# A graph network in four layers: weights of the next layer loaded beside tile 76, edge sums as two rounded parts, carries by halves

## The edit

The next layer's weights and bias are loaded into tiles that outlive a layer: for "cv" at the end of heads_pass, for the other two by SyncE ahead of the row load of tile 76. S2 falls from 6 to 5, and the loop for further chunks takes one chunk a pass. The gathered rows are split by ScalarE and VectorE into a rounded and a remaining part, which `sel`, now float32r, multiplies. ScalarE rounds all six weight slices before the first chunk. The carries and their copies to SBUF go by halves of 384 columns. The first four fetches read their indices in place. At step 1 TensorE multiplies half of tile 0 before it transposes tile 1.

```diff
--- before.py
+++ after.py
@@
...
 UNROLL = 4
-S2 = 6
+S2 = 5
 SG = 5
...
@@
...
         g["rows"] = sb("rows", [P, S2, D])
-        heads_pass(nc, g, a, x1, agg, x2[0:N, :])
+        g["w_st"], g["w_const"] = sb("next_st", [P, KC, D]), sb("next_const", [P, 2, D])
+        heads_pass(nc, g, a, x1, agg, x2[0:N, :], (a["L2_gnn_W"], a["L2_gnn_b"], 0))
         for k, dt in (("w_hi", F32R), ("w_lo", F32R)):
             g[k] = sb("next_" + k, [P, KC, D], dt)
-        g["w_const"] = sb("next_const", [P, D])
-        conv_layer(nc, g, "cv", x2, x3[0:N, :], a["L2_gnn_W"], a["L2_gnn_b"], res=x2)
-        conv_layer(nc, g, "c3a", x3, x2[0:N, :], a["L3_gnn_W1"], a["L3_gnn_b1"])
-        conv_layer(nc, g, "c3b", x2, out, a["L3_gnn_W2"], a["L3_gnn_b2"], res=x3, last=True)
+        conv_layer(nc, g, "cv", x2, x3[0:N, :], 0, (a["L3_gnn_W1"], a["L3_gnn_b1"], 1), res=x2)
+        conv_layer(nc, g, "c3a", x3, x2[0:N, :], 1, (a["L3_gnn_W2"], a["L3_gnn_b2"], 0))
+        conv_layer(nc, g, "c3b", x2, out, 0, None, res=x3, last=True)
+def load_next(sp, g, what, done):
+    weights, bias, k = what
+    for s in range(KC):
+        sp.dma_start(g["w_st"][:, s, :], weights[s * P:(s + 1) * P, :]).then_inc(done, 16)
+    sp.dma_start(g["w_const"][:, k, :], bias.partition_broadcast(P)).then_inc(done, 16)
...
@@
-def heads_pass(nc, g, a, x1, agg, x2):
+def heads_pass(nc, g, a, x1, agg, x2, following):
...
@@
...
         halved, spread, rooted, shifted, polished = sem("halved"), sem("spread"), sem("rooted"), sem("shifted"), sem("polished")
+        next_in = sem("next_in")
         block = ctx.enter_context(nc.Block())
...
@@
...
             over_tiles(sp, step)
+            load_next(sp, g, following, next_in)
+            sp.wait_ge(next_in, 16 * (KC + 1))
...
@@
-def conv_layer(nc, g, tag, table, out, weights, bias, res=None, last=False):
+def conv_layer(nc, g, tag, table, out, turn_of, following, res=None, last=False):
@@
...
         scrap_s = sb("scrap_s", [P, 3])
-        sel, car = sb("sel", [P, S2, P]), sb("car", [P, S2, P])
+        sel, car = sb("sel", [P, S2, P], F32R), sb("car", [P, S2, P])
         sums = sb("sums", [P, S2, D])
-        ix2 = sb("ix2", [P, 2, 2], I32)
-        w_st = sb("w_st", [P, KC, D])
+        ix2 = sb("ix2", [P, 2], I32)
+        w_st = g["w_st"]
         ix = sb("ix", [P, UNROLL], I32)
...
@@
...
         root, rstd, shift = sb("root", [P, 2, 1]), sb("rstd", [P, 2, 1]), sb("shift", [P, 2, 1])
-        w_hi, w_lo, const = g["w_hi"], g["w_lo"], g["w_const"]
+        w_hi, w_lo, const = g["w_hi"], g["w_lo"], g["w_const"][:, turn_of, :]
         turned_ps = ctx.enter_context(nc.psum_tensor(f"{tag}_turned_ps", [P, 8, P], F32))
...
@@
...
         arrived = [sem(f"arrived{j}") for j in range(S2)]
-        w_in = [sem(f"w_in{s}") for s in range(KC)]
-        c_in, w_rounded, w_split = sem("c_in"), sem("w_rounded"), sem("w_split")
+        next_in, w_rounded, w_split = sem("next_in"), sem("w_rounded"), sem("w_split")
+        rows_high, rows_split = sem("rows_high"), sem("rows_split")
         r_copied, r_in, r_ready, r_added, r_kept, r_put = (sem("r_copied"), sem("r_in"), sem("r_ready"), sem("r_added"),
                                                            sem("r_kept"), sem("r_put"))
+        r_high, r_split = sem("r_high"), sem("r_split")
+        high_of = [hi[:, b, :, :].rearrange("p s c -> p (s c)") for b in range(2)]
+        low_of = [lo[:, b, :, :].rearrange("p s c -> p (s c)") for b in range(2)]
         block = ctx.enter_context(nc.Block())
-        def rest_pairs(eng, body):
+        def rest_chunks(eng, body):
...
             with eng.If(total > S2 * P):
-                with eng.Fori(0, (NC - S2) // 2) as r:
-                    with eng.If(total > r * (2 * P) + S2 * P):
+                with eng.Fori(0, NC - S2) as r:
+                    with eng.If(total > r * P + S2 * P):
                         body(r)
...
         def _(sp):
-            for s in range(KC):
-                sp.dma_start(w_st[:, s, :], weights[s * P:(s + 1) * P, :]).then_inc(w_in[s], 16)
-            sp.dma_start(g["w_const"][:, :], bias.partition_broadcast(P)).then_inc(c_in, 16)
...
                     return
+                if following is not None and isinstance(t, int) and t == NT // UNROLL * UNROLL:
+                    sp.wait_ge(w_split, KC)
+                    load_next(sp, g, following, next_in)
                 if at_least(t, UNROLL):
...
@@
...
             over_tiles(sp, step)
+            if following is not None:
+                sp.wait_ge(next_in, 16 * (KC + 1))
...
@@
...
             for c in range(S2):
-                pool.wait_ge(kept, c + 1)
+                pool.wait_ge(kept, 2 * c + 2)
                 put_sum(g["put2_i"][:, c:c + 1], c, put)
...
             def rest(r):
-                nc.gpsimd.tensor_copy(ix2[:, 0, :], g["src2_i"][:, bass.ds(r * 2 + S2, 2)]).then_inc(r_copied, 1)
-                nc.gpsimd.tensor_copy(ix2[:, 1, :], g["put2_i"][:, bass.ds(r * 2 + S2, 2)]).then_inc(r_copied, 1)
+                nc.gpsimd.tensor_copy(ix2[:, 0:1], g["src2_i"][:, bass.ds(r + S2, 1)]).then_inc(r_copied, 1)
+                nc.gpsimd.tensor_copy(ix2[:, 1:2], g["put2_i"][:, bass.ds(r + S2, 1)]).then_inc(r_copied, 1)
                 pool.wait_ge(r_copied, r * 2 + 2)
                 take_wait(nc, g, scrap_s[:, 0:1])
-                for j in range(2):
-                    source(ix2[:, 0, j:j + 1], rows[:, j, :], r_in)
-                for j in range(2):
-                    pool.wait_ge(r_kept, r * 2 + (j + 1))
-                    take_wait(nc, g, scrap_s[:, j + 1:j + 2])
-                    put_sum(ix2[:, 1, j:j + 1], (S2 - 2) + j, r_put)
-                pool.wait_ge(r_put, r * 32 + 32)
-            rest_pairs(pool, rest)
+                source(ix2[:, 0:1], rows[:, 0, :], r_in)
+                pool.wait_ge(r_kept, r * 2 + 2)
+                take_wait(nc, g, scrap_s[:, 1:2])
+                put_sum(ix2[:, 1:2], S2 - 1, r_put)
+                pool.wait_ge(r_put, r * 16 + 16)
+            rest_chunks(pool, rest)
             def fetch(t, slot, turn):
-                if at_least(t, UNROLL):
-                    pool.wait_ge(built, t - UNROLL + 1)
+                if not at_least(t, UNROLL):
+                    nc.gpsimd.indirect_dma_start(more[:, slot, :], None, table, bass.IndirectOffsetOnAxis(ap=g["one_i"][:, t:t + 1], axis=0),
+                                                 bounds_check=2 * N - 1, oob_is_err=False).then_inc(more_in[slot], 16)
+                    return
+                pool.wait_ge(built, t - UNROLL + 1)
                 nc.gpsimd.tensor_copy(ix[:, slot:slot + 1], g["one_i"][:, bass.ds(t, 1)]).then_inc(indexed, 1)
-                pool.wait_ge(indexed, t + 1)
+                pool.wait_ge(indexed, t - (UNROLL - 1))
                 take_wait(nc, g, scrap_p[:, 0:1])
...
@@
...
                                 ALU.is_le, ALU.mult).then_inc(done, 1)
+            def split_w(s):
+                dve.wait_ge(w_rounded, s + 1)
+                v.tensor_tensor(g["w_lo"][:, s, :], w_st[:, s, :], g["w_hi"][:, s, :].bitcast(F32), ALU.subtract).then_inc(w_split, 1)
+            def rows_low(slot, b, done):
+                v.tensor_tensor(low_of[b], rows[:, slot, :], high_of[b].bitcast(F32), ALU.subtract).then_inc(done, 1)
             for c in range(S2):
                 pick(slice(c, c + 1), c, ready)
-            for s in range(KC):
-                dve.wait_ge(w_rounded, s + 1)
-                v.tensor_tensor(g["w_lo"][:, s, :], w_st[:, s, :], g["w_hi"][:, s, :].bitcast(F32), ALU.subtract).then_inc(w_split, 1)
+            split_w(0)
+            for c in range(S2):
+                dve.wait_ge(rows_high, c + 1)
+                if c >= 2:
+                    dve.wait_ge(added, 2 * (c - 2) + 2)
+                rows_low(c, c % 2, rows_split)
+                split_w(c + 1)
             def rest(r):
-                dve.wait_ge(r_in, r * 32 + 32)
-                for j in range(2):
-                    pick(bass.ds(r * 2 + (S2 + j), 1), j, r_ready)
-            rest_pairs(dve, rest)
-            dve.wait_ge(c_in, 16)
+                dve.wait_ge(r_in, r * 16 + 16)
+                pick(bass.ds(r + S2, 1), 0, r_ready)
+                dve.wait_ge(r_high, r + 1)
+                rows_low(0, 0, r_split)
+            rest_chunks(dve, rest)
...
@@
...
                 y3, p3 = ys.rearrange("p (a f) -> p a f", a=2), prods[s2][:, :, 0:HALF]
-                c3 = const[:, :].rearrange("p (a f) -> p a f", a=2)
+                c3 = const.rearrange("p (a f) -> p a f", a=2)
                 dve.wait_ge(multiplied, t + 1)
...
@@
...
         def _(act):
-            def keep(j, b, done):
-                nc.scalar.activation(sums[:, j, :].rearrange("p (a f) -> p a f", a=2), prods[b][:, :, 0:HALF], ACT.Copy).then_inc(done, 1)
-            def round_(s):
-                act.wait_ge(w_in[s], 16)
+            def keep(j, b, half, done):
```

(90 more changed lines are left out.)

## The computation

```python
def gcn_conv(x, W, b, src, dst, n_nodes):
    h = x @ W
    deg = segment_sum(ones_like(dst), dst)
    dinv = where(deg > 0, rsqrt(deg), 0.0)
    norm = dinv[src] * dinv[dst]
    msgs = h[src] * norm[:, None]
    return segment_sum(msgs, dst) + b

x = layernorm(x + conv_L2(x))                          # "cv"
h = relu(gcn_conv(x, W1, b1, src, dst, n))             # "c3a"
x = layernorm(x + gcn_conv(h, W2, b2, src, dst, n))    # "c3b"
```

## Where the time went without the edit

| what | value |
|---|---|
| median of 3 runs | 3779.89 us (3779.47 to 3781.56) |
| profiled execution | 3778.99 us, its span 3777.3 us |
| granted TensorE clock, mean | 0.964 |
| TensorE matmul busy | 3500.6 us (93%) |
| VectorE busy | 2435.7 us (64%) |
| ScalarE busy | 1453.9 us (38%) |
| GpSimd busy | 1142.3 us (30%) |

### One profiled run, no edit

The page is one execution under the profiler, slowest core; times in us unless marked ns, Lnnn a source line. Parts: engine busy times, 40 slices in busy tenths (PEclk is TensorE's granted clock), DMA queues, the critical chain, the costliest instruction groups (busy, mean ns, idle before and its releaser), DMA issues. The chain is left out here.

```text
span 3777.3 us, 63814 instructions
## 1 busy us (share of the span) xinstructions
PE 3500.6 (93%) x20657; PEld 3312.2 (88%) x20657; DVE 2435.7 (64%) x4799; ACT 1453.9 (38%) x1968; POOL 1142.3 (30%) x1621
## 2 busy tenths in 40 slices
PE   7999999999999798179996999996999998899999
PEld 6999999999999455059996999996999997899999
DVE  4978888248534598358884777774444443677777
ACT  3333343222222355036663444443333333344443
POOL 6550211324522200448883212212221221222121
PEclk9999999999999899589998999998999999999999
DMA  4888999768864698236663333333333333455554
GB/s 121 284 261 275 273 294 298 241 206 256 254 207 153 192 307 280 91 121 221 218 214 129 128 127 124 129 130 130 120 129 126 125 130 142 137 184 186 182 182 145
DMA packets 358542, 703.74 MB, mean 186 GB/s; under 512 B 85061, under 2 KB 177954, under 8 KB 358410
## 3 DMA queue, kind: packets, MB, share of 16 engines
q1 hardware_dynamic: 243194, 472.36, 40.0%
q10 hardware_dynamic: 70160, 155.79, 10.8%
q0 software_dynamic: 45056, 73.90, 6.8%
HBM read 430.14 MB, written 378.00 MB: 214 GB/s over the span
## 5 line engine op out<-in xcount | busy, mean ns | idle before, releaser
L741 DVE TENSOR_TENSOR fr_lo<-fr_ins,fr_hi 128x768 fp32r<-128x768 f32 x158 | 152.0, 962 | 197.4 <-ACT fr_hi L1176 194.2
L2464 DVE SCALAR_TENSOR_TENSOR c3a_y<-c3a_prod,dinv,next_const 128x768 f32<-128x768 f32 x79 | 80.4, 1017 | 288.9 <-PE c3a_prod L2622 288.9
L1318 PE MATMUL fr_prod<-fr_w_hi,fr_hi 128*128 128x396 f32 x948 | 258.9, 354 | 7.6 <-DVE fr_lo L741 7.2
L1318 PE MATMUL fr_prod<-fr_wu_hi,fr_hi 128*128 128x396 f32 x948 | 253.9, 349 | 0.0
L1318 PE MATMUL fr_prod<-fr_w_lo,fr_hi 128*128 128x396 f32 x948 | 250.8, 346 | 0.0
L1318 PE MATMUL fr_prod<-fr_w_hi,fr_lo 128*128 128x396 f32 x948 | 250.0, 345 | 0.0
L2622 PE MATMUL c3a_prod<-next_w_hi,c3a_hi 128*128 128x384 f32 x948 | 248.9, 344 | 0.0
L2622 PE MATMUL c3b_prod<-next_w_hi,c3b_hi 128*128 128x384 f32 x948 | 248.9, 344 | 0.0
L2622 PE MATMUL cv_prod<-next_w_hi,cv_hi 128*128 128x384 f32 x948 | 248.7, 344 | 0.0
L1318 PE MATMUL fr_prod<-fr_wu_lo,fr_hi 128*128 128x396 f32 x948 | 248.6, 343 | 0.0
L1318 PE MATMUL fr_prod<-fr_wu_hi,fr_lo 128*128 128x396 f32 x948 | 248.2, 343 | 0.0
(11 more groups left out here) (598 smaller groups left out, 9018.2 us busy)
## 6 DMA issues: line engine op xcount, KB each, us to landing
x<-fr_zrow SPq DMA_DIRECT2D x156, 384.0 KB
x<-up_x_o ACTq DMA_DIRECT2D x78, 396.5 KB, 4.0
h<-fr_outs SPq DMA_DIRECT2D x78, 396.0 KB, 3.3
u<-fr_outs SPq DMA_DIRECT2D x78, 396.0 KB, 2.9
up_ut<-u SPq DMA_DIRECT2D x78, 396.0 KB, 4.7
agg<-fr_zrow SPq DMA_DIRECT2D x78, 390.0 KB
turned_x<-fr_ins SPq DMA_DIRECT2D x79, 384.0 KB
fr_ins<-turned_x SPq DMA_DIRECT2D x79, 384.0 KB, 4.6
```

The lines of the kernel that those rows point to most:

```text
L741: v.tensor_tensor(lo[:, s2, :, :], whole, hi[:, s2, :, :].bitcast(F32), ALU.subtract).then_inc(split_done, 1)
L1318: made = nc.tensor.matmul(prods[s2][:, bank, 0:c1 - c0], l[:, s2, s, :], w[:, s, c0:c1], start=(s == 0 and i == 0), stop=(s == KC - 1 and ...
L2464: v.scalar_tensor_tensor(y3, p3, g["dinv"][:, bass.ds(t, 1)], c3, ALU.mult, ALU.add).then_inc(prod_read, 1)
```

## Measured

Change in run time: -0.2%.

The changed kernel took 3773.47 us (median of 20 runs, 3766.46 to 3777.61), the kernel before 3780.03 us (20 runs). The ratio is 0.998, with a 95% interval of 0.9974 to 0.9986. So the kernel is faster, by 6.6 us, and not by the 18 us of the forecast, whose range ended at 3772.

What follows compares the result with a forecast made beforehand. TensorE sets the pace inside a convolution, so only the three layer starts gain: 6.3 us a layer, 19 us for three, against 1 us for competing weights and c3b's row loads. Predicted 3762 us, range 3748 to 3772.

Steps and rivals of the forecast that it cites:

- Without the weight transfers the rows should come earlier: Start of cv: with no weights loading beside the first gather, the first copy of a sum starts near 2008, 3 us sooner.
- A chunk step: Layer start: four steps instead of five, not shorter, about 2.9 us each; in cv the last copy starts near 2020, 4 us sooner.
- Reading the first fetch's indices in place: Layer start, at the first fetch: dropping the index copy and its wait gives about 0.8 us more.
- Multiplying half of tile 0 before tile 1 is transposed: Layer start: the first multiplication can start after the split, near 2630.8 instead of 2632.79; 1.5 us of that counted.
- The rival by which the edges fill a sixth chunk: Layer starts: over 640 edges give every layer a serial loop pass, about 17 us each, 3812 us; chance of slower 0.03.
- Loading the next weights beside the last tiles: Layer end: weights compete with the last tiles' transfers; 1 us set against the gain for this and c3b's row loads.

## Review

### Why the forecast missed: the gather did not land sooner

The main cause: at the start of a convolution, what SyncE issues ahead of the gather sets when the first edge rows land. The change took the weights away from there, and SyncE's next instructions, the row loads of the first four tiles (1.5 MB, twice that in c3b), moved into their place. In cv the first rows landed 7.8 us after their issue, against 7.5 us before. With those row loads held back until the gathered rows were there, and nothing else altered, they landed after 4.2 us and the kernel took 3763.33 us, beside 3781.78 us of the kernel before on the same chip, a ratio of 0.9949. With 1.5 MB of weights loaded in their stead the landing was 7.2 us again and the time 3770.77 us beside 3783.03, a ratio of 0.9977. In c3b, with its 3 MB, the landing was 7.5 us, no longer than in cv; how it depends on the bytes was not tried, nor what the loads delay on the way from issue to landing.

Where the gain of 6.6 us came from: one edge chunk less. The kernel before with five chunks instead of six and no other edit took 3773.53 us against 3781.78 us, a ratio of 0.9978; the whole change has 0.998. The other parts together gave nothing that these intervals can show. They paid together with the held row loads: on that chip the changed kernel with held row loads took 10.2 us less than the kernel before with five chunks. Holding the loads in the kernel before was not tried.

Point by point:

- "Without the weight transfers the rows should come earlier", the first copy 3 us sooner in each layer. This step failed. The forecast took one competitor away and did not ask which transfers follow it in SyncE's order; it named the row loads for c3b alone, as part of 1 us for all. Relative to the layer's start the first copy came 0.3 us later in cv, at the same time in c3a and 0.2 us later in c3b: 9 us of the 18 are missing here. With the row loads held the first copy came 3.3, 3.0 and 3.4 us sooner than in the kernel before, as forecast, and the three layers were 9.3 us shorter than in the changed kernel.
- The Trainium skill, page "DMA: Bandwidth & Descriptors", section "Queues, rings and completion order", says that a DMA engine takes turns, packet by packet, between the queues that have work. From 2006 on the trace of the changed kernel fits that, with 0.35 MB of SyncE's loads and 0.28 MB of gathers moved in the same 2 us, though it shows no single engine. Up to 2006 it shows no turns: 3.4 us after its issue the gather had moved nothing, while with the row loads held the gathers had moved 0.39 MB by then. Why, no run shows.
- A chunk step (a chunk of edge rows added up, joined to the one before and copied) of about 2.9 us, four instead of five. This was right: 2.86 us a step in cv from the first half copy of chunk 0 to that of chunk 4, with a first step of 4.0 us at the low clock and later ones of 2.3 to 2.8. The stretch from the first copy to the end of the last one shrank by 1.2, 2.3 and 1.8 us, where the forecast's step makes it about 1. Taking out the split of the rows altogether, which leaves TensorE in float32 but without 2.0 us of waiting ahead of its first matmul, gave 3769.88 us beside 3781.78, a ratio of 0.9966; so the split did not help.
- Reading the first fetch's indices in place, without the copy of them, was to give 0.8 us. This term failed too. From the end of the last copy of a sum to the first fetch it is 4.6 us after and 4.8 before in cv and in c3b. In c3a it is 6.4 against 4.8, so this term was 0.2 us twice and a loss of 1.6 once: a loss of 1.2 us in three layers instead of a gain of 2.4. In cv GpSimd still idles 2.8 us between the end of the last put and the fetch, where it was 3.0 with the copy. The loss in c3a is no accident of one execution: it is 6.1 to 6.5 us there in all six kernels with the changed code and 4.8 to 4.9 in both with the old. The last put, the row loads that the first scales release and the first fetch in c3a, after and then before:

```profile
2617.56 0.98 POOL L2401 DMA_INDIRECT x<-c3a_sums,put_i  x1 [1.00 <-ACT c3a_sums L2525]
2618.13 1.17 SPq L2387 DMA_DIRECT2D c3a_row<-x  x2
2623.15 1.04 POOL L2424 DMA_INDIRECT more<-x,one_i  x1 [4.61 <-issue]
```

```profile
2619.04 0.98 POOL L2386 DMA_INDIRECT x<-c3a_sums,put_i  x1 [1.60 <-ACT c3a_sums L2499]
2619.98 1.17 SPq L2374 DMA_DIRECT2D c3a_row<-x  x2
2622.01 0.18 POOL L2412 COPY c3a_ix<-one_i 128x1 int32<-128x1 int32 x1 [1.98 <-DMA x<-c3a_sums,put_i]
```

  Between put and row loads lie 0.57 us after and 0.94 us before. The traces fit a put whose bytes now fall in among the row loads: the last put of c3a landed 4.0 us after its issue, with 80 of its packets moved from 2620 to 2622 beside 0.65 MB of row loads, against 2.1 us before. With the row loads held there is one more such wait, 6.2 us in c3b, where the row loads still moved 0.5 MB from 3192 to 3194 and the put at 3193.53 landed after 3.8 us. Keeping the row loads off the put was not tried.
- Multiplying half of tile 0 before tile 1 is transposed, 1.5 us a layer. This term failed too. The multiplication does start 2.1 us sooner after the first build (4.6 us instead of 6.7). But tile 0's last matmul was done 13.7, 14.3 and 13.7 us after the first build (cv, c3a, c3b; the transposes of tile 2 follow at once), against 14.1, 14.3 and 14.3 before: 0.4, 0.0 and 0.6 us sooner. In c3a nine pairs of matmuls ran at the spacing of 0.64 us of the low clock after the early start, against four before. With TensorE's old order put back alone, the stretch from the first build to the layer's end grew by 0.8 us on average, and the time (3774.74 us beside 3783.03, ratio 0.9975) did not part from the changed kernel's.
- The rival by which the edges fill a sixth chunk, so that every layer runs a serial pass of the loop (3812 us), did not come about: each layer after has five gathers and five puts.
- Loading the next weights beside the last tiles was to cost part of 1 us, and cost nothing that can be told: in cv one build came 1.6 us later than its rhythm, while the layer's gain shrank only from 1.5 to 1.3 us between tile 75 and its end; in c3a it stayed at 0.8.

### What to carry to other kernels

Before counting on the bandwidth that a moved transfer frees, read what the same issuing engine has next in its order: if that has no wait, it takes the place at once, and a gather that the stage waits for gains nothing until that too is held. When several edits come together, try the smallest one alone; here the constant S2 by itself gave as much as all of them. Work that shortens a matmul but puts a ScalarE and a VectorE pass ahead of it need not pay at a stage start, where TensorE is waiting for its first rows: here it put 2.0 us ahead of the first matmul.

### What the runs showed of the hardware

The first gather of a layer, 128 rows of 3 KB, landed 4.0 to 4.2 us after its issue with no plain load beside it, and 7.0 to 8.1 us in all kernels where 1.5 MB or more of plain loads began to be issued less than 1 us before it. TensorE's granted clock rose at different times after the first matmul of a layer. Window tables at the start of cv, before and then after (the columns are us, busy time of TensorE, weight load, VectorE, ScalarE, GpSimd, granted clock, DMA share, GB/s):

```profile
2008.00:2010.00 2.00, 1.93 (x3) 1.17 (x4) 0.00 (x0) 0.00 (x0) 0.33 (x1) 0.50 1.02 412
2010.00:2011.00 1.00, 1.00 (x3) 0.54 (x2) 0.00 (x0) 0.00 (x0) 0.00 (x0) 0.52 0.99 403
2011.00:2013.00 2.00, 2.00 (x8) 1.20 (x7) 0.39 (x1) 1.54 (x2) 0.30 (x1) 1.00 1.02 383
```

```profile
2016.00:2018.00 2.00, 2.00 (x6) 1.08 (x4) 1.14 (x2) 0.49 (x1) 1.17 (x1) 0.50 0.12 46
2018.00:2019.00 1.00, 1.00 (x3) 0.69 (x3) 0.00 (x0) 0.34 (x1) 0.00 (x0) 0.54 0.26 99
2019.00:2021.00 2.00, 1.84 (x8) 0.98 (x7) 1.08 (x2) 1.53 (x4) 1.02 (x1) 1.00 0.00 0
```

Before, TensorE worked without a break from 2008.08 and was granted 2.4 GHz by 2011; after, its first matmul was at 2012.40, with gaps between the chunks, and it stood at 1.2 GHz until about 2019.
